# Cross attention: values and sums of a key tile in one visit of TensorE, and the last tile's sums inverted in place

## What was changed

On TensorE the sums of a key tile follow right behind its values, at positions 2, 6, 10 and 14, so that a step has four visits in place of eight; the transposes of the maxima move from position 2 to 3. ScalarE's copies of the turned maxima move by one position, its read of the values from 10 to 11, and its copy of the query's high part from 11 to 13. The last tile's sums no longer go through memory: VectorE inverts the 128x512 sums in two halves, and GpSimd and the store follow by halves; the programs of SyncE, GpSimd and VectorE have one tail step less.

```diff
@@ cross_attention, sync @@
 def step(g, s, first=False, last=False, tail=False):
     k = NS * g + s
-    old = known(first, s, 3) and not (tail and s >= 3)
-    if known(first, s, 4) and not (tail and s >= 4):
+    old = known(first, s, 3) and not (tail and s >= 2)
+    if known(first, s, 4) and not (tail and s >= 3):
         load_inverses(back(g, s, 4, NS))
...
-straight(step, NS, ROUNDS, 4)
+straight(step, NS, ROUNDS, 3)
 for i in range(2):
-    sp.wait_ge(o_st[i], 16 * NS * ROUNDS // 2)
+    c = slice(i * E // 2, (i + 1) * E // 2)
+    sp.wait_ge(o_ok, LAST + i + 1)
+    sp.dma_start(sh.d_x2[LAST * P:(LAST + 1) * P, c], o[:, LAST % 2, c]).then_inc(o_st[LAST % 2], 16)
+sp.wait_ge(o_st[0], 16 * NS * ROUNDS // 2)
+sp.wait_ge(o_st[1], 16 * (NS * ROUNDS // 2 + 1))
@@ gpsimd @@
-straight(step, NS, ROUNDS, 4)
+straight(step, NS, ROUNDS, 3)
+p = LAST % 2
+pool.wait_ge(pv_rd, LAST + 1)
+pool.wait_ge(o_st[p], 16 * (LAST // 2))
+pool.wait_ge(x1_ld[p], 16 * (LAST // 2 + 1))
+for i in range(2):
+    c = slice(i * E // 2, (i + 1) * E // 2)
+    pool.wait_ge(recip_ok, LAST + i + 1)
+    pool.tensor_tensor(o[:, p, c], pv[:, p, c], rsum[:, p, c], ALU.mult).then_inc(scaled_ok, 1)
+    pool.wait_ge(scaled_ok, LAST + i + 1)
+    pool.tensor_tensor(o[:, p, c], o[:, p, c], x1[:, p, c], ALU.add).then_inc(o_ok, 1)
@@ tensor @@
 at = slot(g, s, first, tail, j)
 if at:
     scores(k, s, first, *at)
-if j % HH in (1, 3):
+if j % HH == 2:
     d, i = (2, j // HH + 1) if j < 3 * HH else (1, 0)
     if known(first, s, d) and not (tail and s >= d):
-        if j % HH == 1:
-            values(k, g, s, first, d, i)
-        else:
-            sums(k, s, first, d, i)
-if j == 2 and known(first, s, 1) and not (tail and s >= 1):
+        values(k, g, s, first, d, i)
+        sums(k, s, first, d, i)
+if j == 3 and known(first, s, 1) and not (tail and s >= 1):
     pe.wait_ge(part_ok, NPART * k)
...
@@ scalar @@
-if 3 <= j < 3 + HH and known(first, s, 1) and not (tail and s >= 1):
-    h = j - 3
+if 4 <= j < 4 + HH and known(first, s, 1) and not (tail and s >= 1):
+    h = j - 4
...
-if j == 11 and more:
+if j == 13 and more:
     high(0, *ahead(g, s, 2))
 if known(first, s, 2) and not (tail and s >= 2):
-    if j == 10:
+    if j == 11:
         read_values(k, s, first)
     if j == 12:
         read_sums(k, g, s, first)
@@ vector @@
-if known(first, s, 3) and not (tail and s >= 3) and m == 13:
+if known(first, s, 3) and not (tail and s >= 2) and m == 13:
     invert(g, s, first)
...
-straight(step, NS, ROUNDS, 3)
+straight(step, NS, ROUNDS, 2)
+p = LAST % 2
+dve.wait_ge(sum_rd, LAST + 1)
+dve.wait_ge(scaled_ok, LAST - 1)
+for i in range(2):
+    c = slice(i * E // 2, (i + 1) * E // 2)
+    dve.reciprocal(rsum[:, p, c], ssum[:, p, c]).then_inc(recip_ok, 1)
```

More of the change, by code:

```diff
@@ L1068, in cross_attention @@
     HALF_M = NM // 2
+    LAST = NS * ROUNDS - 1
     NF = HH * E // P
```

## The program it belongs to

```python
def _L0_xattn_ref(q, k, v):          # q: (8, 256, 512), k = v = ctx_2048: (8, 256, 512)
    h = 8
    qh = q.reshape(b * h, d // h, m)
    kh = k.reshape(b * h, d // h, -1)
    vh = v.reshape(b * h, c // h, -1)
    scale = 1.0 / jnp.sqrt(d // h)
    qk = jnp.einsum('bdm,bdn->bmn', qh, kh) * scale
    sm = jax.nn.softmax(qk, axis=-1)
    ret = jnp.einsum('bmn,bcn->bcm', sm, vh)
    return ret.reshape(b, c, m)
...
x = x + _L0_xattn_ref(_layernorm(x, axis=-1), ctx_2048, ctx_2048)
```

## The kernel as it stood

| | |
|---|---|
| time, median of 3 runs | 2242.19 us (2238.92 to 2243.8) |
| profiled execution | 2243.37 us, its span 2240.3 us |
| busy share of the span: PE, DVE, ACT, POOL | 91%, 66%, 56%, 39% |
| granted clock of TensorE, mean | 0.963 |
| row scores (L1321), maxima (L1487) | mean 476 ns, 684 ns |
| exponentials (L1424) | mean 597 ns |

### One profiled run, no edit

One profiled execution on the slowest core, in us unless ns is written; L12 is line 12 of the kernel. 1 busy time (PEld: TensorE's weight loads), 2 busy tenths in 40 slices (PEclk: granted clock), 3 DMA queues, 4 the chain that ended last, 5 costly groups with the idle time before them and its releaser, 6 DMA issues. The chain is left out here.

```text
span 2240.3 us, 32184 instructions
## 1 busy us (share of the span) xinstructions
PE 2043.8 (91%) x9864; PEld 1550.9 (69%) x9864; DVE 1480.1 (66%) x2207; ACT 1262.5 (56%) x2501; POOL 883.0 (39%) x695
## 2 busy tenths in 40 slices
PE   6977999999999996995999999999996799996798
PEld 4866788888888884784888888888884333331677
DVE  5875776776777674783877776776763777661653
ACT  3545665665665661553765665665662477774432
POOL 1333543543543532232535535535533123321532
PEclk9998999999999997997999999999998699998899
DMA  3214221222221203224312213311211978872523
GB/s 117 73 72 149 75 72 42 75 84 81 79 70 47 71 29 105 87 85 145 90 53 56 80 55 95 94 56 52 80 38 52 259 209 240 228 203 83 164 85 103
DMA packets 199419, 220.23 MB, mean 98 GB/s; under 512 B 18848, under 2 KB 125472, under 8 KB 199328
## 3 DMA queue, kind: packets, MB, share of 16 engines
q1 hardware_dynamic: 199328, 219.13, 33.1%
HBM read 176.61 MB, written 42.47 MB: 98 GB/s over the span
## 5 line engine op out<-in xcount | busy, mean ns | idle before, releaser
L958 DVE SCALAR_TENSOR_TENSOR s_cb<-s_b_hs,convp,s_cb 128x510 f32<-128x510 f32 (+2 forms) x384 | 286.7, 747 | 359.0 <-ACT s_cb L852 341.2
L917 POOL TENSOR_TENSOR s_h_lo<-s_hf,s_h_hi 128x512 fp32r<-128x512 f32 x128 | 170.5, 1332 | 401.0 <-ACT s_h_hi L861 400.3
L852 ACT ACTIVATE s_cb<-s_b_hs,convp 128x512 f32<-128x512 f32 x128 | 99.2, 775 | 299.5 <-PE s_b_hs L182 298.8
L902 POOL TENSOR_TENSOR s_w_lo<-s_raw,s_w_hi 128x512 fp32r<-128x512 f32 x128 | 194.4, 1539 | 172.2 <-ACT s_w_hi L819 171.7
L1487 DVE TENSOR_REDUCE x_mx<-x_b_s 128x1 f32<-128x512 f32 x256 | 167.9, 684 | 72.3 <-PE x_b_s L1321 71.8
L838 ACT ACTIVATE s_lm<-s_csl,cs 128x128 f32<-128x128 f32 x512 | 199.9, 390 | 0.0
L1424 ACT ACTIVATE x_pt<-x_b_t 128x512 f32<-128x512 f32 x256 | 148.8, 597 | 76.9 <-PE x_b_t L1334 73.1
L182 PE MATMUL s_b_hs<-x_hi,s_w_hi 128*128 128x512 f32 x512 | 141.5, 399 | 34.5 <-POOL s_w_lo L902 29.0
L754 PE MATMUL s_b_out<-s_o_hi,s_h_hi 128*128 128x512 f32 x512 | 152.3, 419 | 19.0 <-DVE acc L946 19.0
L525 DVE SCALAR_TENSOR_TENSOR b_cb<-b_pin,convp,b_cb 128x510 f32<-128x510 f32 (+2 forms) x192 | 142.8, 745 | 38.4 <-ACT b_cb L465 28.7
L1321 PE MATMUL x_b_s<-x_stack_k,x_stack_q 96*128 96x512 f32 x256 | 123.8, 492 | 33.7 <-DMA x_stack_q<-query_lo 19.7
(11 more groups left out here) (174 smaller groups left out, 4700.2 us busy)
## 6 DMA issues: line engine op xcount, KB each, us to landing
s_raw<-in_winT SPq DMA_DIRECT2D x128, 256.0 KB, 4.0
s_csl<-decay_rows SPq DMA_DIRECT2D x128, 256.0 KB, 3.7
s_raw<-in_woutT SPq DMA_DIRECT2D x64, 256.0 KB, 4.0
cbt_rows<-b_cbt SPq DMA_DIRECT2D x16, 768.0 KB, 3.5
s_cbt<-cbt_rows SPq DMA_DIRECT2D x32, 384.0 KB, 6.3
b_raw<-in_winT SPq DMA_DIRECT2D x32, 256.0 KB, 4.2
x_stack_k<-key_hi SPq DMA_DIRECT2D x32, 256.0 KB, 4.2
x_stack_q<-query_hi SPq DMA_DIRECT2D x32, 256.0 KB, 5.8
```

The source lines that it names most:

```text
L902: pool.tensor_tensor(w, src, hi.bitcast(F32), ALU.subtract).then_inc(lo_ok, 1)
L917: pool.tensor_tensor(h_lo[:, s2 // HPG, s2 % HPG, :], hf[:, s2 % 2, :], h_hi[:, s2 // HPG, s2 % HPG, :].bitcast(F32), ALU.subtract).then_i ...
L958: dve.scalar_tensor_tensor(out=o, in0=two(b_hs[s % 2][:, :])[:, :, 0:S - d], scalar=sh.convp[:, bass.ds(j, 1), CTAPS - 1 - d], in1=o, op0= ...
```

## On the chip

New time over old: 1.0098, so slower.

The changed kernel takes 2262.82 us (2261.92 to 2265.43, 4 runs) where the kernel before takes 2240.56 us (2236.87 to 2243.8, 4 runs): a ratio of 1.0098, 95% interval 1.0083 to 1.0114. It is slower by 22 us. The profiled executions span 2259.7 and 2240.3 us, a difference of 19.4 us, which is taken apart here.

A forecast was written before the change was run, and what follows sets the result against it. TensorE was taken to set the pace in attention, a step of 17.64 us, with little slack against VectorE. Steps +15.4, ScalarE +2 and the end -7.5 gave about +10: 2252 us, range 2236 to 2268.

The forecast's parts named there:

- The run over the step boundary: Attention, scores 15, 0, 1, 2: VectorE's 1.03 us split between maxima 15 and 0 delays scores 2; 5.55 us.
- Two ordinary runs: Attention: four scores wait for VectorE's maxima; with its long visit each takes about 4.43 us, against 4.30 for two short ones.
- The run with the transposes of the maxima: Attention: four scores whose wait for VectorE is filled by the transposes; 4.29 us.
- the term: Attention steps: each takes 18.70 us, 1.06 more than before; over 14.5 steps +15.4 us.
- The saving of a merge: TensorE, values and sums visits joined: 0.1 us each at entry, exit and between; 0.3, four times a step, 1.2.
- ScalarE's term: Attention: ScalarE's two reads, packed ahead of the next visit, may add some 2 us.
- The end: Last tile's sums: 10.98 us of DMA round trips become half-tile inversion, 1 us, and four GpSimd half operations, about 3.5: -7.5.
- The sum: Whole kernel: +15.4 + 2 - 7.5, about +10 us: 2252 us; chance of slower 0.62.

## Review

### Why the prediction got the direction and half of the size

**The main cause.** The changed kernel is 22 us slower (2262.82 against 2240.56): its end gained, and its steps lost 30 us (with the new end alone, and the visits as before, the kernel took 2232.42). Between two merged visits stand four row scores in a row (a run of four), on two banks, and the later ones wait until VectorE has taken the maxima of the first two. The wait is long where VectorE's work at the end of a step (the split of the maxima into three parts, and in the first four steps a block of ones) now falls into the middle of such a run: 0.99 us in an ordinary step, 3.38 in a step with a block of ones, where before an ordinary step had none and a step with a block 1.66. With the memsets of ones moved to GpSimd the same kernel took 2244.57 us, and with row scores and maxima moved by two positions besides, so that the split no longer stands in mid-run, 2235.05 us. The merged visits were the same in all three. What remains is open in part: in the last of these an ordinary step still takes 18.4 us, where it took 17.7 with separate visits.

**The run over the step boundary: right, and close.** The prediction said that the scores of positions 15, 0, 1 and 2 stand in one run, that the 1.03 us split between the maxima 15 and 0 makes scores 2 wait, and that this run with its visit takes 5.55 us. It took 5.53. Two ordinary runs were forecast at 4.43 us and took 4.39. The run with the transposes of the maxima was forecast at 4.29, its wait filled by them, and took 4.55. A step was forecast at 18.70 us and took 18.86.

**The step that missed: the first round.** The prediction took one step for all and priced each of 14.5 steps at 1.06 us more; the block of ones that VectorE sets at the end of the first four steps, 1.76 us right behind the split, was in no term. Before, two scores and a visit covered half of the 3.36 us that split and block take: TensorE waited 1.66 us in such a step, and its granted clock stayed at 1.00. In a run of four TensorE stood for 3.38 us, and then ran at half clock for some 5 us: a score of 0.50 us took 0.80, a visit of 1.06 us took 1.94, and the granted clock of the step was 0.86. Of the 15 intervals from one set of transposes to the next, three grew by 4.5 to 4.9 us, 13.9 together, where the term held 3.2. The changed kernels with and without the memsets in the steps differ by 18 us, the sums of their 15 intervals by 13.3, and the step ahead of these by another 2.4.

**The saving of a merge: right in size, but not kept.** It was put at 0.3 us a visit. The merged visit measured 1.86 us against 2 x 0.99, and with maxima of half the length one run of four took 4.00 us, as the saving asks. With full maxima an ordinary run of four takes 4.39 us where two runs of two, each with its visit, take about 4.3: the wait gives all of it back.

**ScalarE's term: not seen.** Some 2 us were put down to its reads of the values and of the sums, now one position apart. TensorE's waits for the exponentials are 2.9 us in all after and 1.0 before; that is small beside the rest, and no run isolates it.

**The end: right, mis-sized by a little.** 7.5 us were forecast to come off the last tile's path, 6.3 came, and the end alone, put into the kernel before, took 2232.42 us (ratio 0.9963, 0.9950 to 0.9976). What was too small is the inversion: an estimated 1 us for half a tile measured 1.68. So the path is not one half inversion and four half operations of GpSimd, as forecast at 3.5 us, but both inversions, 3.36, and behind them two operations of 0.72; GpSimd's first two are done meanwhile. It took 4.97. The Trainium skill, on the page "VectorE: DVE Perf Modes", section "First, the fixed hardware budget", says that VectorE's pipe runs a reciprocal as an iterative division, with a repeat count of 8. The trace fits that in kind, though not with a factor of 8: 3.36 us for 512 elements a lane is 6.2 times the 0.54 us of the normalisation of as many.

**The sum.** Forecast: +15.4 for the steps, +2 for ScalarE, -7.5 for the end, +10. Read from the two traces: +11.8 for the twelve later intervals, +13.9 for the three of the first round, -6.3 for the end: +19.4. The forecast 2252 us stood 11 under the measured 2262.82, and 10.7 is what the first round's block of ones and clock cost above the term. That the rest agrees so well is in part luck: ScalarE's 2 us didn't show, the end gained 1.2 us less, and the two cancel in part, as do the misses of the single runs within a step.

### What to carry to other kernels

Merging two short visits of an engine also doubles the run between them: count what the engine next to it must finish inside one run, by its banks and its time a piece, before counting the switches saved. Walk the seams too, the end of a step and the first rounds, since what a producer does once a step or only at the start is partly hidden in short runs and bare in long ones. The part of a change that shortens a serial end is worth trying alone: here it gives 0.37% by itself.

### What the runs showed of the hardware

A wait of 3.38 us of TensorE was followed by half clock for some 5 us (scores 0.80 and transposed scores 0.63 us, visits 1.94), and one of 1.66 us, in the same steps of the kernel before, was not (granted clock 1.00). The cost of the long wait was so about 5 us a step, of which the wait itself, grown against the ordinary 0.99 us, is 2.4. The length of one wait doesn't tell it alone: with the memsets moved to GpSimd most steps had a wait of 0.99 us and kept a granted clock of 1.00, but one in which a wait of 0.53 us had begun 1.7 us before it went on at half clock for some 4 us and took 20.96 us in place of 18.9.

A small cast of VectorE (128x16, f32 to bf16) took 1.17 us in place of 0.20 where a subtraction of GpSimd of 1.33 us had begun 0.22 us earlier, and ended within 0.1 us of it. The Trainium skill, on the page "SBUF — State Buffer", section "Who interferes with whom", says that VectorE and GpSimd share a pair of ports, that a cast can take that pair, under conditions on its operands, and that whoever issues first holds it for the whole instruction. The trace agrees, to the end of the instruction.

The block of ones, 32x2048 in f32, takes VectorE 1.76 us with 0.48 us of idle time ahead of it that no wait explains.
